# Four buffer sets for the last stages, a seven-call rounding, and more list thresholds

## The diff under test

The stages mxa, gated and mxb get four buffer sets. Batches 0 to 7 take sets 0, 1, 0, 1, 2, 3, 0, 1; sets 2 and 3 are the ten tiles of P, which are free once the last attention group is done. A set has five buffers instead of six, so several results go to other buffers, and the last product of the gated stage now waits for the residual addition on GpSimd. The rounding takes the nearest grid value as the smaller of two roundings, in seven calls. The list thresholds are counted from the longest possible list (six instead of four). The scheduler's durations and lanes are set to match.

```diff
+EB = -(-TILES * 128 // SB)
+TAIL_LANE = (0, 1, 0, 1, 2, 3, 0, 1)
+TAILS = max(TAIL_LANE) + 1
+def lane_before(b):
+    return max([p for p in range(b) if TAIL_LANE[p] == TAIL_LANE[b]], default=-1)
...
-    "mxa": ("D2 G1.2 D.4 A1.9 D1.2 G1.4 A.63 D3.2 D3.1 G1.4 P.45 A.6 P.9 G1.4<3 D.75<12,13", [(10, 11), (12, 14)], 2),
+    "mxa": ("D2 G1.2 D.4 A1.9 D1.2 G1.4 A.63 D2.2 D2.9 G1.4 P.45 A.6 P.9 G1.4<3 D.75<12,13", [(10, 11), (12, 14)], TAILS),
...
     if stage == "mxa":
-        return [("comb", 4 * UNIT[2, u] + 3, 1), ("mxb", u - 2, 14)] if k == 0 else [("wquant", 0, 5)] if k == 12 else []
+        if k == 3 and TAIL_LANE[u] >= 2:
+            return [("val", NB * NG - 1, 2)]
+        return [("comb", 4 * UNIT[2, u] + 3, 1), ("mxb", lane_before(u), 14)] if k == 0 else [("wquant", 0, 5)] if k == 12 else []
...
-        tb = [[sb(f"tb{i}{j}", [128, 4, 128]) for j in range(6)] for i in range(2)]
+        tb = [[sb(f"tb{i}{j}", [128, 4, 128]) for j in range(5)] for i in range(2)]
+        lane_t = [[t[:, :, :] for t in lane] for lane in tb]
+        lane_t += [[P[:, 5 * i + j, :].rearrange("p (j c) -> p j c", c=128) for j in range(5)] for i in range(2)]
...
-                then(e.tensor_tensor(c4, by_e(inc)[:, :, T - 1:T].to_broadcast([128, 8, 4]),
-                                     slots.unsqueeze(1).to_broadcast([128, 8, 4]), ALU.is_gt), "c")
+                then(e.tensor_tensor(c4, by_e(inc)[:, :, T - 1:T].to_broadcast([128, 8, EB]),
+                                     slots.unsqueeze(1).to_broadcast([128, 8, EB]), ALU.is_gt), "c")
...
-            def nearest(f, u_, bufs):
-                u, p, q, st, r = bufs
-                e.tensor_scalar(p, r, 2.0, 0.125, ALU.is_ge, ALU.mult).then_inc(*f.step(u_, "p"))
-                e.tensor_scalar(q, r, 4.0, 0.25, ALU.is_ge, ALU.mult).then_inc(*f.step(u_, "q"))
-                e.scalar_tensor_tensor(out=st, in0=p, scalar=0.125, in1=q, op0=ALU.add, op1=ALU.add).then_inc(*f.step(u_, "st"))
-                e.scalar_tensor_tensor(out=p, in0=st, scalar=MAGIC, in1=u, op0=ALU.mult, op1=ALU.add).then_inc(*f.step(u_, "r1"))
-                e.scalar_tensor_tensor(out=r, in0=st, scalar=-MAGIC, in1=p, op0=ALU.mult, op1=ALU.add).then_inc(*f.step(u_, "r2"))
-                yield
-                e.tensor_tensor(p, r, u, ALU.subtract).then_inc(*f.step(u_, "d1"))
-                e.scalar_tensor_tensor(out=q, in0=p, scalar=2.0, in1=st, op0=ALU.mult, op1=ALU.is_ge).then_inc(*f.step(u_, "d2"))
-                e.tensor_tensor(q, q, st, ALU.mult).then_inc(*f.step(u_, "d3"))
-                e.tensor_tensor(r, r, q, ALU.subtract).then_inc(*f.step(u_, "d4"))
+            def nearest(f, u_, u, r, t):
+                e.tensor_scalar(t, r, 2.0, 0.5, ALU.is_ge, ALU.max).then_inc(*f.step(u_, "p"))
+                e.scalar_tensor_tensor(out=r, in0=r, scalar=4.0, in1=t, op0=ALU.is_ge, op1=ALU.add).then_inc(*f.step(u_, "e"))
+                e.scalar_tensor_tensor(out=t, in0=r, scalar=MAGIC / 4, in1=u, op0=ALU.mult, op1=ALU.add).then_inc(*f.step(u_, "r1"))
+                yield
+                e.scalar_tensor_tensor(out=u, in0=r, scalar=(MAGIC + 1) / 4, in1=u, op0=ALU.mult, op1=ALU.add
+                                       ).then_inc(*f.step(u_, "r2"))
+                e.scalar_tensor_tensor(out=u, in0=r, scalar=-0.25, in1=u, op0=ALU.mult, op1=ALU.add).then_inc(*f.step(u_, "r3"))
+                e.tensor_tensor(t, t, u, ALU.min).then_inc(*f.step(u_, "mn"))
+                e.scalar_tensor_tensor(out=t, in0=r, scalar=-MAGIC / 4, in1=t, op0=ALU.mult, op1=ALU.add).then_inc(*f.step(u_, "r"))
...
-                    h = (T[4], T[5], T[1])[c]
+                    h = (T[4], T[1], T[0])[c]
...
+                    if c == NF - 1:
+                        w.wait_ge(*p_ga.at(b, "x"))
```

More of the change, by code:

```diff
@@ L94 @@
     "heads": ("P.45 A.6 P.9 D.7", [(0, 1), (2, 3)], 1),
[3 rows of a table removed]
+    "mxa": ("D2 G1.2 D.4 A1.9 D1.2 G1.4 A.63 D2.2 D2.9 G1.4 P.45 A.6 P.9 G1.4<3 D.75<12,13", [(10, 11), (12, 14)], TAILS),
+    "mxb": ("D2 G1.2 D.4 A1.9 D1.2 G1.4 A.63 D2.2 D2.9 G1.4 P.45 A.6 P.9 G1.4<3 D.75<12,13 S.1+3",
+            [(10, 11), (12, 14)], TAILS),
     "gated": ("D2 G1.2 D1.2 G1.2 A1.9<2 A1.6<3,4 P.45 A.6 P.88 A.69 P.88<7 A.69 P.88<7 A.69 D2.5 P.45 D3.6 G1.2 A1.6 P.45 A.6 "
               + "P.88<20 A.69 D.75 P.88<20 D.75 " + "".join(
-                  f"P.88<20 A.69<{20 + 5 * c},{21 + 5 * c} D.75 P.88<20 D.75 " for c in range(1, NF)) + "P2.6 G1.4<16 D.7<36,37",
+                  f"P.88<20 A.69<{20 + 5 * c},{21 + 5 * c} D.75 P.88<20 D.75{'<34,37' if c == NF - 1 else ''} " for c in range(1, NF))
+              + "P2.6 G1.4<16 D.7<36,37",
               [(6, 7), (8, 9), (10, 11), (12, 13), (15, 16), (19, 20)]
-              + [x for c in range(NF) for x in ((21 + 5 * c, 23 + 5 * c), (24 + 5 * c, 25 + 5 * c))] + [(36, 38)], 2),
+              + [x for c in range(NF) for x in ((21 + 5 * c, 23 + 5 * c), (24 + 5 * c, 25 + 5 * c))] + [(36, 38)], TAILS),
 }
@@ L191, in timetable @@
             for k, step in enumerate(steps):
-                queues.setdefault((stage, u % lanes, step[0]), []).append((u, k))
+                lane = TAIL_LANE[u] if stage in ("mxa", "gated", "mxb") else u % lanes
+                queues.setdefault((stage, lane, step[0]), []).append((u, k))
     before, after = {}, {}
@@ L250, with __init__ @@
 class Flow:
-    def __init__(self, sems, steps):
+    def __init__(self, sems, steps, lane_of=None):
         self.sems, self.steps, self.count = sems, {s: i for i, s in enumerate(steps.split())}, [0] * len(sems)
+        self.lane_of = lane_of
     def place(self, u, name):
+        if self.lane_of:
+            lane = self.lane_of[u]
+            return lane, self.lane_of[:u].count(lane) * len(self.steps) + self.steps[name]
         lane = u % len(self.sems)
@@ L290, in sem, with flow, tail_flow @@
             return ctx.enter_context(nc.semaphore(name))
-        def flow(name, steps, lanes=1):
-            return Flow([sem(f"{name}_{i}") for i in range(lanes)], steps)
+        def flow(name, steps, lanes=1, lane_of=None):
+            return Flow([sem(f"{name}_{i}") for i in range(lanes)], steps, lane_of)
+        def tail_flow(name, steps):
+            return flow(name, steps, TAILS, TAIL_LANE)
         bank = [ctx.enter_context(nc.psum_tensor(f"bank{i}", [128, 512], F32)) for i in range(8)]
@@ L330, in build @@
         b3, mixw, ffnw = small[:, 40:43], small[:, 43:44], small[:, 44:45]
-        slots, kth, part = small[:, 45:49], small[:, 0:KB], small[:, 64:65]
+        slots, kth, part = small[:, 45:45 + EB], small[:, 0:KB], small[:, 64:65]
         go_on, bt = small[:, 65:65 + 8 * TILES], small[:, 193:193 + 2 * NE].rearrange("p (e c) -> p e c", e=NE)
@@ L339, in build @@
         rt = sb("rt", [128, 5, 8 * TILES])
-        rs = sb("rs", [128, 24 + KB + 2 * TILES + 32])
+        rs = sb("rs", [128, 24 + KB + 2 * TILES + 8 * EB])
         rk = sb("rk", [128, KB, 8])
@@ L344, in build @@
         sm_a, sm_m = sb("sm_a", [128, 44]), sb("sm_m", [128, 104])
-        sm_p, sm_f = [sb(f"sm_p{i}", [128, 144]) for i in range(2)], [sb(f"sm_f{i}", [128, 112]) for i in range(2)]
+        sm_p, sm_f = [sb(f"sm_p{i}", [128, 144]) for i in range(2)], [sb(f"sm_f{i}", [128, 112]) for i in range(TAILS)]
         ix = [sb(f"ix{i}", [128, 4, 8], U32) for i in range(2)]
@@ L389, in build @@
         t_wq, a_wq = flow("t_wq", "w"), flow("a_wq", "abs w")
[L390 to L398, removed]
+        d_wq = flow("d_wq", "am sc rc u p e r1 r2 r3 mn r o")
+        t_mx = [tail_flow(f"t_mx{v}", "z o") for v in "ab"]
+        a_mx = [tail_flow(f"a_mx{v}", "z abs zt") for v in "ab"]
+        d_mx = [tail_flow(f"d_mx{v}", "bn agg eps nm am sc rc p e r1 r2 r3 mn r x") for v in "ab"]
+        p_mx = [tail_flow(f"p_mx{v}", "rs u o x") for v in "ab"]
+        t_ga = tail_flow("t_ga", "n g v d s f g0 u0 g1 u1 g2 u2 o")
+        a_ga = tail_flow("a_ga", "z n xn g v d n2 zf g0 g1 g2")
+        d_ga = tail_flow("d_ga", "bn agg eps nm t1 t2 t3 s1 s2 sc z2 bn3 ag3 t4 t5 t6 m0 h0 m1 h1 m2 h2 x")
+        p_ga = tail_flow("p_ga", "rs rs2 rs3 x")
         rows, bank_of = timetable()
@@ L447, in last_row @@
         def last_row(n):
-            return flat(tb[1][2 + n % SG])
+            return flat((tb[1][2], tb[1][3], tb[1][4], tb[0][4])[n % SG])
         def sync_program(e):
@@ L816, in run @@
                 def run(b):
-                    t_, name = tb[b % 2], ("mxa", "mxb")[v]
+                    t_, name = lane_t[TAIL_LANE[b]], ("mxa", "mxb")[v]
                     o = take(name, b, 10, a_mx[v].at(b, "zt"))
@@ L831, in gated @@
             def gated(b):
-                T = tb[b % 2]
+                T = lane_t[TAIL_LANE[b]]
                 xn, zf = flat(T[2]), flat(T[2])
@@ L845, in gated @@
                 w.wait_ge(*d_ga.at(b, "sc"))
-                turn(o, T[4][:, :, :]).then_inc(*t_ga.step(b, "s"))
+                turn(o, T[3][:, :, :]).then_inc(*t_ga.step(b, "s"))
                 yield
@@ L864, in gated @@
```

(97 more changed lines are left out.)

## The computation

```python
x = x + 0.5 * moe(layernorm(x))          # 8 experts, top 2
x = x + attention(layernorm(x))          # 16 heads, causal
x = x + 0.5 * moe(layernorm(x))
x = x + 0.5 * mx_linear(layernorm(x))    # "mxa"
x = x + gated(layernorm(x))              # "gated"
x = x + 0.5 * mx_linear(layernorm(x))    # "mxb"

def mx_linear(x):     # rows in blocks of 32; weight quantized in the same way
    scales = maximum(max(abs(blocks)) / 7.5, 1e-30)
    q = nearest_on_grid(blocks / scales)   # grid of fp6 e2m3: steps 1/8, 1/4, 1/2
    return (q * scales) @ wd.T + bias      # a tie goes to the lower grid value
def gated(x):
    xn = rmsnorm(x, mix_w)
    x = x + scan(h = a * h + sigmoid(g) * tanh(v))   # a = 0.001 + 0.998 sigmoid(d)
    xn = rmsnorm(x, ffn_w)
    return x + (silu(xn @ Wgate.T) * (xn @ Wup.T)) @ Wout.T
```

## Where the time went without the edit

| | |
|---|---|
| median of 3 runs | 1397.19 us (1393.78 to 1403.59) |
| profiled execution, time and span | 1402.1 us, 1400.4 us |
| mean granted TensorE clock | 0.842 |
| busy over the span: PE, DVE, ACT, POOL | 1020.7, 874.1, 628.5, 535.3 us |
| 1110 to 1180 us: PE, DVE, ACT, POOL busy | 59.8, 53.6, 41.9, 19.2 of 70 us |
| 1180 to 1250 us | 42.6, 52.1, 31.6, 24.6 of 70 us |
| 1250 to 1295 us | 24.0, 33.0, 11.7, 23.2 of 45 us |
| 1325 to 1368 us | 28.7, 20.2, 18.3, 7.5 of 43 us |
| 1368 to 1401 us | 8.8, 21.1, 5.6, 9.5 of 33 us |

### One profiled run, no edit

The page is one execution under the profiler, slowest core; times in us unless marked ns, Lnnn a source line. Parts: engine busy times, 40 slices in busy tenths (PEclk is TensorE's granted clock), DMA queues, the critical chain, the costliest instruction groups (busy, mean ns, idle before and its releaser), DMA issues.

```text
span 1400.4 us, 21086 instructions
## 1 busy us (share of the span) xinstructions
PE 1020.7 (73%) x6869; PEld 722.0 (52%) x6869; DVE 874.1 (62%) x2457; ACT 628.5 (45%) x1341; POOL 535.3 (38%) x730
## 2 busy tenths in 40 slices
PE   1058875978999997799899738989991386664273
PEld 1048865655655764346567625646571356643132
DVE  5526573647665766456564536866659778858646
ACT  2135653345464564344457413636751264452241
POOL 2424245127321124565122472432418722344312
PEclk9999997799898998588899859968995698887576
DMA  9958987664544533434445755623114243400000
GB/s 332 361 198 283 326 313 232 199 214 149 173 167 137 171 104 88 166 98 128 135 155 194 248 164 196 227 79 124 64 54 158 64 155 117 162 29 14 15 0 16
DMA packets 84461, 217.33 MB, mean 155 GB/s; under 512 B 14848, under 2 KB 43392, under 8 KB 69760
## 3 DMA queue, kind: packets, MB, share of 16 engines
q1 hardware_dynamic: 76160, 199.18, 42.1%
q0 software_dynamic: 8192, 16.79, 4.1%
HBM read 160.86 MB, written 54.53 MB: 154 GB/s over the span
## 4 chain that ended last, share of the span: by engine, by line
PE 51%; DVE 11%; DMA 11%; issue 9%; POOL 8%; ACT 5%; SPq 4%; POOLq 0%; DVEq 0%; ACTq 0%
PE bank L584 45%; PE bank L596 5%; POOL z_scratch L1481 4%; DMA Qs<-q_scratch 3%; DMA q_scratch<-ab 2%; DMA tb<-in_wr 1%; POOL yg L1493 1%; SPq L542 1%; SPq L554 1%; DVE sm_m L1090 1%; DMA y_scratch<-yt 1%; ACT tb L1277 1%; DMA z_scratch<-zb,pos 1%; DMA k_scratch<-ab 1%; DMA yg<-y_scratch,pos 1%
## 5 line engine op out<-in xcount | busy, mean ns | idle before, releaser
L1090 DVE TENSOR_REDUCE sm_m<-bank 128x4 f32<-128x512 f32 x320 | 212.2, 684 | 118.6 <-PE bank L584 117.9
L1515 POOL TENSOR_SCALAR_AFFINE_SELECT P<-P 128x256 f32<-128x256 f32 (+1 forms) x320 | 118.1, 375 | 351.3 <-ACT P L1367 347.6
L1367 ACT ACTIVATE P<-bank 128x512 f32<-128x512 f32 x320 | 179.7, 598 | 106.4 <-PE bank L584 105.3
L584 PE MATMUL bank<-zh,wt 128*128 128x256 f32 x1272 | 204.8, 311 | 14.6 <-DVE zh L1021 5.5
L1029 DVE SCALAR_TENSOR_TENSOR hlo<-bank,hhi 128x512 fp32r<-128x512 f32 x212 | 144.2, 687 | 101.4 <-ACT hhi L1316 100.8
L584 PEld LDWEIGHTS bank<-zh,wt 128*128 128x128 f32 x1272 | 179.8, 211 | 27.3 <-issue 12.1
L1316 ACT ACTIVATE hhi<-bank 128x512 fp32r<-128x512 f32 x212 | 125.8, 598 | 104.6 <-PE bank L584 99.2
L584 PE MATMUL bank<-hhi,wt 128*128 128x256 f32 x848 | 159.7, 312 | 5.2 <-ACT yb L1324 5.2
L1481 POOL DMA_INDIRECT z_scratch<-zb,pos x128 | 127.7, 997 | 85.6 <-DVE pos L1010 50.4
L1493 POOL DMA_INDIRECT yg<-y_scratch,pos x128 | 124.5, 972 | 90.9 <-issue 54.9
L584 PE MATMUL bank<-Ks,Qs 32*128 32x256 f32 (+2 forms) x512 | 112.2, 455 | 64.1 <-DMA Qs<-q_scratch 52.2
(11 more groups left out here) (184 smaller groups left out, 1702.3 us busy)
## 6 DMA issues: line engine op xcount, KB each, us to landing
wt<-w_scratch SPq DMA_DIRECT2D x106, 1025.0 KB, 5.6
zin<-z_scratch SPq DMA_DIRECT2D x106, 128.0 KB, 3.1
y_scratch<-yt SPq DMA_DIRECT2D x106, 128.0 KB
w_scratch<-wt SPq DMA_DIRECT2D x8, 1024.0 KB, 8.1
q_scratch<-ab SPq DMA_DIRECT2D x32, 256.0 KB
k_scratch<-ab SPq DMA_DIRECT2D x32, 256.0 KB
Ks<-k_scratch SPq DMA_DIRECT2D x64, 128.0 KB, 3.2
Qs<-q_scratch SPq DMA_DIRECT2D x64, 128.0 KB, 3.3
```

The source lines that it names most:

```text
L584: return e.matmul(o, lhs, rhs, start=start, stop=stop, **kw)
L1090: e.tensor_reduce(bn_m[:, k, s_, :], blocks(shared("maxi", i, 0, s_)), AX.X, ALU.max).then_inc(*d_max.step(i, f"m{s_}"))
L1367: e.activation(P[:, (2 * i + s_) % PR, :], shared("scor", i, 0, s_), ACT.Exp, scale=SCALE).then_inc(*a_sc.step(i, f"e{s_}"))
L1515: e.affine_select(out=v, in_=v, compare_op=ALU.is_ge, fill=0.0, base=0, channel_multiplier=-1, pattern=pattern).then_inc(*p_sc.step(i, f"m ...
```

## Expected

The prediction took the kernel's end to be bound by a chain of latencies, not a busy engine. Wait 21 us, rounding 4.4 us and VectorE relief 7 us summed to 32 us, giving 1365 us, range 1335 to 1393.

## Timing with the edit

Run time went down by 6.3%.

The changed kernel takes 1312.16 us (median of 10 runs, 1301.85 to 1322.24) against 1397.26 us before, 85 us less. The ratio, 0.937 (interval 0.9329 to 0.9411), is that of the fast runs: three of the changed kernel's ten, of over 1321 us, count as slow and are left out of it. Its profiled execution took 1318.8 us with a span of 1317.0 us and a mean granted clock of 0.875 (0.842 before).

The account below looks back on a forecast made before the run.

Parts of the forecast that it names:

- The list thresholds: Lists of expert work: the changed thresholds were called small and expected to cost nothing visible; no time was put on them.
- 21 us because the last batch need not wait for a buffer set: Last batch's first linear: with four sets it can start at about 1274 instead of 1295 us, 21 us.
- 4.4 us for the shorter rounding: Last batch's chain: nine VectorE calls become seven, saving 2.2 us a rounding, which stands there twice, 4.4 us.
- 7 us because VectorE is relieved: Last batches' gated stage: fewer calls of batches 4 and 5 among those of 6 and 7, some 7 us, estimated.
- the last combination as fixed at 1273.2 us: Last combination of expert outputs: its start at 1273.2 us was the point from which the last batch's earlier start was counted.
- tails that push the experts back: Slower case, chance 0.09: calls of batches 3, 4, 5 push the last combination from 1273 to 1310, end about 1408 us.
- should be done by then: Buffer sets 2 and 3: batches 2 and 3 should be finished when 6 and 7 follow; part of the 21 us.
- a chain of latencies and not a busy engine: Kernel's end: latencies bound it, with VectorE busy only 20.2 of 43 us in the gated part.
- The 1.06 and 1.17 us: Old rounding: lengths of the comparison and the product, taken for the two calls that go.

## Afterwards

### Why the prediction was wrong

The forecast was 1365 us, 32 us faster, by three terms that all lie behind the last combination of expert outputs: 21 us because the last batch need not wait for a buffer set, 4.4 us for the shorter rounding, and 7 us because VectorE is relieved. The kernel became 85 us faster, and the main cause lies ahead of it: with four buffer sets the scheduler, which lays out every engine's queue ahead of time, sends the attention of the last batch and the last routing ahead of the first batches' tails (their passes through mxa, gated and mxb). The last routing went from 1060.8 to 978.2 us, and the stretch from 1050 to 1120 us in which TensorE worked 18.9 of 70 us is filled (52.0 of 70). The last combination follows, from 1273.2 to 1180.4 us. It takes both parts: four sets with the priorities of two took 1357.6 us, the new priorities with two sets 1381.9, both together 1312.2, neither 1373.3 (all with the new rounding).

The step that failed: the sum took the last combination as fixed at 1273.2 us and asked only how much sooner the last batch may start behind it. It is at 1180.4, 92.8 us sooner, and the stretch behind it did not get shorter at all (127.2 us before, 136.6 after). The prediction knew only the bad side of a reordering, tails that push the experts back; the number of sets also sets the length of the chain behind each tail, and so who goes first in the rest of the kernel.

The 21 us for the wait were read rightly from the kernel before, but they were not gained in the changed one. The prediction took it that batches 6 and 7 follow 2 and 3 in their sets, and that 2 and 3 "should be done by then". With four sets and the priorities of two that is so: batch 7 started 1.8 us after the last combination, and the kernel took 15.7 us less than with two sets and the same priorities. In the changed kernel the experts had moved ahead of these tails too: batches 2 and 3 handed over their sets only at about 1200 and 1205 us, and batches 6 and 7 started 19.9 and 24.5 us after the last combination, much as before (22.0 and 26.1).

What was not seen is that two limits lay 21 us apart in the kernel before: the tails handed on from batch to batch, and the experts ahead of them. With the new priorities and two sets the last combination was at 1166.5 us, and the kernel still took 1381.9, because each set went through its batches 93 us apart and came free for the last batch only 120 us after the last combination (24 us with four sets). With four sets and the old priorities the last batch started right behind its experts, at 1241 us, so these were the limit. Only lifting both brought the large gain.

The rounding was undersized. 4.4 us were put on it, two calls in each of the last batch's two linears, 2.2 us a rounding; with the nine calls put back in the same order the kernel took 19.6 us more. What one rounding saves was put too high: VectorE's work over the span fell by 17.1 us (874.0 to 856.9) over 16 full-size roundings, 1.1 us each. What was too low was their number. The prediction counted two, on the chain of one batch; in the changed kernel four tails end together (the last linears finish between 1298 and 1313 us), eight roundings lie behind the last combination, and VectorE is busy 115.2 of the last 137 us. The traces show 9.6 us of the saving behind the last combination; where the rest of the 19.6 lies is open.

The relief of 7 us went the other way. The prediction expected fewer calls of batches 4 and 5 among those of 6 and 7; all four were in flight together, and the stretch from the last combination to the end grew from 127.2 to 136.6 us. The prediction read the end as a chain of latencies and not a busy engine; with four batches in it, it is VectorE's. The list thresholds were not tested alone.

The trace agrees with the Trainium skill, Perfetto Trace Analysis, Optimization Strategy, which says that where the busiest engine changes over time, interleaving the stretches may help: before, TensorE was the busiest from 960 to 1050 us (87.8 of 90) and VectorE and GpSimd from 1050 to 1120 (60.3 and 55.3 of 70, TensorE 18.9); after, TensorE works 66.2 and 52.0 us of the two, with GpSimd's gather and scatter beside its experts.

### What to carry to other kernels

Where a list scheduler fixes the instruction order, a buffer count is also a priority: before sizing such a change, run the scheduler's weights for both counts and see which stages change places across the whole kernel. Look for a second limit close behind the one that a change lifts, since either one alone may bring little (here 15.7 us from the sets and nothing from the order, against 61 together). When stages move, check again every wait that the change was to remove: one that is gone in the old order may be back in the new one. Size a saved call by what all batches do in the stretch as it will be after the change, not by the chain of one batch.

### What the runs showed of the hardware

In the traces VectorE calls with two inputs in SBUF and GpSimd calls look as if they took turns. The end of the changed kernel, VectorE's timeline:

```profile
1303.29 0.68 DVE L1176 SCALAR_TENSOR_TENSOR tb<-tb 128x512 f32<-128x512 f32 x1
1304.01 1.42 DVE L1179 SCALAR_TENSOR_TENSOR tb<-tb 128x512 f32<-128x512 f32 x1
1305.46 1.64 DVE L1181 TENSOR_TENSOR tb<-tb 128x512 f32<-128x512 f32 x1
1307.13 0.69 DVE L1183 SCALAR_TENSOR_TENSOR tb<-tb 128x512 f32<-128x512 f32 x1
```

and all engines' timeline of the same stretch, its GpSimd lines:

```profile
1303.45 1.43 POOL L1557 TENSOR_TENSOR tb<-tb,sm_f 128x512 f32<-128x512 f32 x1 [5.79 <-DVE tb L1183]
...
1304.84 1.71 POOL L1560 TENSOR_TENSOR xs<-xs,small 128x512 f32<-128x512 f32 x1
...
1307.90 1.05 POOL L1557 TENSOR_TENSOR tb<-tb,sm_f 128x512 f32<-128x512 f32 x1 [1.35 <-DVE tb L1183]
1308.91 1.27 POOL L1560 TENSOR_TENSOR xs<-xs,small 128x512 f32<-128x512 f32 x1
```

L1179 and L1181 take 1.42 and 1.64 us where their like take 0.69, and GpSimd's two take 1.43 and 1.71 where they take 1.05 and 1.27 undisturbed. Each looks as if it began its own work when the other's ended: L1560 ends at 1306.55, and 0.69 us later would be 1307.24; L1181 ended at 1307.10, 0.14 us off. The 1.06 and 1.17 us that the prediction took for two calls of the old rounding were means of disturbed and undisturbed calls, and calls of the new one in their place are disturbed too (1.01 to 1.17 us). The Trainium skill, SBUF — State Buffer, section on who interferes with whom, says that a VectorE instruction with two SBUF inputs contends with a GpSimd instruction that reads SBUF, and that the later one blocks; the trace agrees.
